# Interaction tower on one core: rotated copies of a field array, interleaved over partitions and loaded with one transfer of 128 partitions each

## The chip, the core and the metric

The kernel runs on one core of a Trainium2 chip. The metric is the device time of one execution in microseconds; the time before is the median of 3 runs.

## What is computed

A batch of 512 samples looks up one 64-wide row in each of 32 tables. Two "CIN" layers follow: each output row is a weighted sum of products of two field rows, taken elementwise over the 64 columns. Then come sums over the columns and a dense net of three layers.

```python
e = jnp.stack([tbl_0[ids[:, 0]], ..., tbl_31[ids[:, 31]]], axis=1)      # 512 x 32 x 64
def _cin_layer(h, h0, W, b):
    Wr = W.reshape(W.shape[0], Hn, Mn)
    x = jnp.einsum('bhd,bmd,ohm->bod', h, h0, Wr) + b[None, :, None]
    return jax.nn.relu(x)
x1 = _cin_layer(h0, h0, W1, b1)                  # 128 rows from 32 x 32 products
direct2 = _cin_layer(x1[:, :64], h0, W2, b2)     # 128 rows from 64 x 32 products
z = jnp.sum(jnp.concatenate([x1[:, 64:], direct2], axis=1), axis=-1)
h = jnp.concatenate([z, dense_ctx], axis=1)
h = jnp.maximum(h @ W_top1 + b_top1, 0.0)
h = jnp.maximum(h @ W_top2 + b_top2, 0.0)
y = h @ W_top3
```

## The kernel before

The batch is cut into 32 tiles of 16 samples (1024 columns: 16 samples by 64). Field rows lie on partitions. A product of all pairs of fields is made as a few elementwise products of a field array with *rotated* copies of itself: partition p of one array holds field p, partition p of the other the field p plus a shift. One 128-partition product with a rotated array is a *chunk*, and TensorE contracts the chunk's 128 partitions with a slice of the weights.

For each tile t:

- **POOL** gathers the table rows with four indirect DMAs (L171) into `fetched`, which has two buffers. It may refill a buffer when `spread_done` says that the tile two before has been stored from it (L164).
- **SP** stores the tile into a scratch in HBM, `embedded` (`spread`, L195 to L202): six DMAs from `SEGMENTS` (L24) write 120 rows of 4 KB, some fields several times, so that every rotated array is a run of consecutive rows. It waits for the six, then issues the loads: `load1` (L215) brings `unrot` (the field array), `rot8` (a copy shifted by 8 fields) and rotated arrays 0 to 3; `load2` (L236) brings rotated arrays 4 to 7. Each array is 128 partitions of 4 KB, 512 KB, and each is brought as two DMAs of 64 partitions (`halves`, L204), because the lower and the upper half take runs of rows that begin at different places. That is 6 stores and 20 loads a tile. `unrot` and `rot8` have a single buffer, so before `unrot` is loaded for tile t the queue waits until VectorE has made all layer-1 products of tile t-1 (L221 to L223). The eight rotated arrays have two buffers, freed by the second-layer chunks (L150, L231, L240).
- **DVE** makes four chunks of layer 1 (L290, `unrot` times rotated array), the product `unrot` times `rot8` (L284), the low part of that product (L297), and 16 chunks of layer 2 (L309, `hid` times rotated array), which go through 8 buffers (`plain2`).
- **PE** contracts: layer 1 (L471, then the middle product at L477), layer 2 (L490). At fp32 the trace counts two matmuls for each one in the code, so a chunk (two banks) is 4 matmuls in the trace.
- **ACT** rounds the middle product (L356), writes the hidden rows (L372) and takes sums (L381).

The middle product is contracted in one pass of a rounded type: partitions 0 to 63 of `middle` hold the rounded product, 64 to 127 what rounding lost, and `w1c_parts` holds a rounded weight on two quarters of the partitions and its low part on the other two.

The order of the first tiles is written out. SP (L248 to L254):

```python
            spread(0, 0, 0)
            load1(0, 0, 0)
            spread(1, 1, 0)
            load2(0, 0)
            load1(1, 1, 0)
            load2(1, 1)
            load(2, 0, 1)
```

PE runs layer 1 of tile 0, five chunks of layer 2 of tile 0, layer 1 of tile 1, and the other eleven chunks of tile 0 (L495 to L499). Then the loop goes: layer 1 of tile t+1, layer 2 of tile t. DVE puts the layer-1 products of tile 1 among the chunks of tile 0 after chunks 3 to 7, and those of tile t+2 among the chunks of tile t after chunks 10 to 15 (`START_LAYER1_AFTER`, `LAYER1_AFTER`), the middle product first.

Of the kernel before, what the change touches and what calls it, by code (L numbers as in the profile page):

```python
# [17 lines left out]
ROTS = FIELDS * HIDDEN // P // 2  # L18
CHUNKS1 = 4
CHUNKS2 = 2 * ROTS  # L20
HALF = P // 2
SHIFTS = (0, 1, 2, 3, 8, 9, 10, 11)

SEGMENTS = ((0, 24, 8), (8, 0, 32), (40, 0, 32), (72, 16, 16), (88, 0, 16), (104, 0, 16))  # L24
BACK_AT, PLAIN_AT, SHIFTED_AT, HALF_SHIFT = 0, 8, 40, 4
SCRATCH_ROWS = 120
MID_BACK = 8

# [18 lines left out]
def cin_tower(nc, tables, ids, bases, w1a, w1b, w1c, w1d, b1, w2, b2, dense_t, wa, wb, bt1, wt2, bt2, wt3, y):  # L47
# [4 lines left out]
    with ctx:  # L52
        def sb(name, shape, dt=F32):
            return ctx.enter_context(nc.sbuf_tensor(name, shape, dt))
# [4 lines left out]
        def sem(name):  # L59
            return ctx.enter_context(nc.semaphore(name))  # L60
# [8 lines left out]
        unrot = sb("unrot", [P, COLS])  # L69
        rot8 = sb("rot8", [P, COLS])  # L70
        rot = sb("rot", [P, 2, ROTS, COLS])
# [14 lines left out]
        wt3_sb = sb("wt3_sb", [P, TOP2 // P])  # L86
        w1d_sb = plain2[:, PLAIN2_SLOTS - 1, CHUNKS1 * P:(CHUNKS1 + 1) * P]
        w1b_sb = plain2[:, PLAIN2_SLOTS - 1, 0:CHUNKS1 * P].rearrange("p (j o) -> p j o", o=P)
# [34 lines left out]
        w1_ready = sem("w1_ready")  # L123
        w1c_summed = sem("w1c_summed")
        w1c_rounded = sem("w1c_rounded")
        plain1_ready = sem("plain1_ready")
# [27 lines left out]
        @block.gpsimd  # L154
        def _(pool):

            pool.wait_ge(ids_loaded, 32)
            nc.gpsimd.tensor_tensor(rows_sb[:], ids_sb[:], rows_sb[:], ALU.add).then_inc(rows_ready, 1)
            pool.wait_ge(rows_ready, 1)

            def rows_of(t, par, turn):

                if not (isinstance(turn, int) and turn == 0):
                    pool.wait_ge(spread_done[par], 16 * len(SEGMENTS) * turn)  # L164
                    pool.sem_inc(waits_passed, 1)
# [24 lines left out]

        @block.sync
        def _(sp):
            sp.dma_start(ids_sb[:], ids).then_inc(ids_loaded, 16)

            def spread(t, par, turn):  # L195

                sp.wait_ge(fetch_done[par], 16 * GATHERS * (turn + 1))
                for row, field, n in SEGMENTS:
                    dst = scratch[bass.ds(t, 1), row:row + n, :]
                    sp.dma_start(dst.rearrange("o m (s c) -> (o m) s c", s=PER_GATHER),  # L200
                                 fetched[field * PER_GATHER:(field + n) * PER_GATHER, par, :]
                                 ).then_inc(spread_done[par], 16)  # L202

            def halves(out, t, first_row, half_step, loaded):  # L204

                for half in range(2):
                    row = first_row + half * half_step
                    sp.dma_start(out[half * HALF:(half + 1) * HALF, :],  # L208
                                 scratch[bass.ds(t, 1), row:row + HALF, :].rearrange("o m c -> (o m) c")
                                 ).then_inc(loaded, 16)  # L210

            def shifted(t, par, j, loaded):
                halves(rot[:, par, j, :], t, SHIFTED_AT + SHIFTS[j], HALF_SHIFT, loaded)

            def load1(t, par, turn):  # L215

                sp.wait_ge(spread_done[par], 16 * len(SEGMENTS) * (turn + 1))
                sp.sem_inc(waits_passed, 1)
                if not (isinstance(t, int) and t == 0):

                    sp.wait_ge(plain1_ready, N1 * t)  # L221
                    sp.sem_inc(waits_passed, 1)
                    sp.wait_ge(mid_product_ready, t)  # L223
                halves(unrot, t, PLAIN_AT, 0, unrot_loaded[par])

                mid_last = isinstance(t, int) and t == 0
                if not mid_last:
                    halves(rot8, t, BACK_AT, 0, rot_a_loaded[par][CHUNKS1])
                for j in range(CHUNKS1):
                    if not (isinstance(t, int) and t < 2):  # L230
                        chunk_made(sp, t - 2, ROTS + j)  # L231
                    shifted(t, par, j, rot_a_loaded[par][j])
                if mid_last:
                    halves(rot8, t, BACK_AT, 0, rot_a_loaded[par][CHUNKS1])

            def load2(t, par):  # L236

                for j in range(CHUNKS1, ROTS):
                    if not (isinstance(t, int) and t < 2):
                        chunk_made(sp, t - 2, ROTS + j)  # L240
                    shifted(t, par, j, rot_b_loaded[par])

# [21 lines left out]
        def _(dve):  # L264

            dve.wait_ge(w1_loaded, 80)
            nc.vector.tensor_tensor(w1c_sb[:], w1c_sb[:], w1d_sb, ALU.add).then_inc(w1c_summed, 1)  # L267
            nc.vector.tensor_tensor(w1_sb[:], w1_sb[:], w1b_sb, ALU.add).then_inc(w1_ready, 1)

            dve.wait_ge(w1c_rounded, 1)  # L270
            for q in (1, 3):
                at = slice(q * QUAD, (q + 1) * QUAD)
                nc.vector.tensor_tensor(w1c_parts[at, :], w1c_sb[at, :], w1c_parts[at, :].bitcast(F32),
                                        ALU.subtract).then_inc(w1_ready, 1)

# [24 lines left out]
            def step(t, par, turn, first=False, layer1_too=True):  # L300

                for c in range(CHUNKS2):
# [36 lines left out]
        def _(act):  # L339
# [119 lines left out]
        def _(pe):  # L459
# [142 lines left out]
```

## Time and profile before

| | |
|---|---|
| median of 3 runs | 1183.59 us (1182.18 to 1184.41) |
| the profiled execution, its own time | 1183.22 us |
| its span, first to last instruction | 1181.4 us |
| mean granted TensorE clock | 0.994 of full speed |
| busy: PE, DVE, ACT, POOL | 1139.1, 819.4, 553.8, 129.4 us |
| DMA | 190.89 MB, 162 GB/s over the span |

The profile is of one execution. Busy time is the sum of an engine's instructions; the timelines give an engine's instructions in order of time, merged where they are alike, with the idle time before them and what ended it. The stretches of a window view give busy time within them.

### The profile page before, as it was taken

What the parts mean: (1) busy time and instruction counts of PE and PEld (TensorE: products, weight loads), DVE (VectorE), ACT (ScalarE), POOL (GpSimd) and SP (SyncE); (2) the same over time, 40 slices, a digit from 0 to 9 for tenths busy, and PEclk for the clock granted to TensorE, in tenths of its full rate; (3) what the DMA queues carried; (4) which work ended last, traced back from release to release, by engine and by line L of the source; (5) the groups of instructions that cost most, each with busy time, mean ns of one, the idle gap of its engine ahead of it and who ended that gap; (6) DMA issues with size and microseconds to landing.
All of it is one profiled execution on the core that took longest, in us unless ns stands there. A gap on an engine that the chain in (4) does not pass through costs nothing.

```text
span 1181.4 us, 13803 instructions
## 1 busy us (share of the span) xinstructions
PE 1139.1 (96%) x2660; PEld 506.7 (43%) x2660; DVE 819.4 (69%) x710; ACT 553.8 (47%) x2251; POOL 129.4 (11%) x165
## 2 busy tenths in 40 slices
PE   1779999999999999999999999999999999999999
PEld 0234444444444444444444444444444444444443
DVE  1658677886666787666778766678866667876660
ACT  0436454445455444545444545544454554445432
POOL 4111111100111110111110011111011111000000
PEclk9889999999999999999999999999999999999999
DMA  7999667877666786766687766678776668876010
GB/s 181 239 215 214 156 159 163 199 170 171 159 155 158 180 197 161 168 157 157 157 196 181 172 157 157 158 169 199 161 176 158 155 158 185 188 165 157 21 36 0
DMA packets 75981, 190.89 MB, mean 162 GB/s; under 512 B 16257, under 2 KB 32129, under 8 KB 75842
## 3 DMA queue, kind: packets, MB, share of 16 engines
q1 hardware_dynamic: 69778, 183.62, 66.6%
q0 software_dynamic: 4096, 4.20, 2.0%
q10 hardware_dynamic: 2096, 2.96, 0.8%
q14 instruction: 8, 0.07, 0.0%
q8 instruction: 3, 0.05, 0.0%
HBM read 174.99 MB, written 15.73 MB: 161 GB/s over the span
## 4 chain that ended last, share of the span: by engine, by line
PE 92%; DMA 3%; SPq 3%; issue 1%; ACT 0%; POOL 0%; DVE 0%; DVEq 0%; ACTq 0%; POOLq 0%
PE acc L490 72%; PE acc L471 17%; DMA embedded<-fetched 2%; SPq L208 2%; PE acc L477 1%; DMA rot<-embedded 1%; SPq L200 1%; PE hid L529 1%; POOL fetched L171 0%; ACT hid L372 0%; DMA fetched<-in_tables,rows_now 0%; DVE plain L309 0%; DMA rows_sb<-in_bases 0%; PE acc L524 0%; PE acc L535 0%
## 5 line engine op out<-in xcount | busy, mean ns | idle before, releaser
L490 PE MATMUL acc<-plain,w_sb 128*128 128x512 f32 x2048 | 890.4, 595 | 8.6 <-DVE plain L309 8.6
L309 DVE TENSOR_TENSOR plain<-hid,rot 128x1024 f32<-128x1024 f32 x512 | 605.5, 1217 | 286.0 <-PE acc L490 282.1
L490 PEld LDWEIGHTS acc<-plain,w_sb 128*128 128x128 f32 x2048 | 390.8, 191 | 490.3 <-issue 479.1
L381 ACT ACTIVATE acc<-acc,b_sb 64x64 f32<-64x64 f32 (+1 forms) x1008 | 290.9, 305 | 200.5 <-PE acc L490 199.6
L372 ACT ACTIVATE hid<-acc,b_sb 32x1024 f32<-32x1024 f32 (+1 forms) x192 | 205.9, 1073 | 337.8 <-DVE plain L309 249.8
L471 PE MATMUL acc<-plain,w_sb 128*128 128x512 f32 x512 | 227.9, 598 | 28.5 <-DVE plain L290 26.8
L381 ACT ACTIVATION_READ_ACCUMULATOR acc<-acc,b_sb (+2 forms) x1008 | 228.1, 226 | 0.4
L290 DVE TENSOR_TENSOR plain<-unrot,rot 128x1024 f32<-128x1024 f32 x128 | 155.3, 1213 | 19.9 <-DMA rot<-embedded 19.7
L471 PEld LDWEIGHTS acc<-plain,w_sb 128*128 128x128 f32 x512 | 97.6, 192 | 153.0 <-issue 147.8
L171 POOL DMA_INDIRECT fetched<-in_tables,rows_now x128 | 122.8, 959 | 57.2 <-issue 31.2
L166 POOL COPY rows_now<-rows_sb 128x4 int32 (+1 forms) x32 | 5.9, 186 | 810.0 <-DMA embedded<-fetched 810.0
L356 ACT ACTIVATE middle<-mid_product 128x1024 fp32r<-128x1024 f32 x32 | 33.9, 1060 | 47.5 <-DVE mid_product L284 47.5
L284 DVE TENSOR_TENSOR mid_product<-unrot,rot 128x1024 f32<-128x1024 f32 x32 | 38.9, 1215 | 17.0 <-issue 16.0
L297 DVE TENSOR_TENSOR middle<-mid_product,middle 64x1024 fp32r<-64x1024 f32 x32 | 39.1, 1222 | 2.1 <-ACT middle L356 1.1
L477 PE MATMUL acc<-middle,w1c_parts 128*128 128x512 f32 x64 | 32.5, 588 | 2.6 <-DVE middle L297 2.6
L477 PEld LDWEIGHTS acc<-middle,w1c_parts 128*128 128x128 f32 x64 | 12.1, 190 | 18.3 <-issue 14.8
L442 ACT ACTIVATE acc<-acc,b_sb 128x512 f32<-128x512 f32 x2 | 1.2, 657 | 24.3 <-PE acc L490 24.3
L333 DVE TENSOR_REDUCE zb<-acc 128x8 f32<-128x512 f32 x2 | 1.3, 686 | 15.0 <-ACT acc L442 15.0
L529 PE MATMUL hid<-plain,rot 128*128 128x512 f32 x16 | 7.0, 592 | 0.0
L267 DVE TENSOR_TENSOR w1c_sb<-w1c_sb,plain 128x128 f32<-128x128 f32 x1 | 0.3, 292 | 7.3 <-DMA b_sb<-in_b 7.3
L529 PEld LDWEIGHTS hid<-plain,rot 128*128 128x128 f32 x16 | 3.0, 190 | 3.8 <-issue 3.8
L453 ACT ACTIVATE plain<-hid,bt_sb 128x512 f32<-128x512 f32 x2 | 1.4, 687 | 5.5 <-PE hid L529 5.5
(22 smaller groups left out, 19.7 us busy)
## 6 DMA issues: line engine op xcount, KB each, us to landing
rot<-embedded SPq DMA_DIRECT2D x576, 256.0 KB, 4.9
unrot<-embedded SPq DMA_DIRECT2D x64, 256.0 KB, 3.8
embedded<-fetched SPq DMA_DIRECT2D x64, 128.0 KB, 4.5
embedded<-fetched SPq DMA_DIRECT2D x96, 64.0 KB, 3.6
fetched<-in_tables,rows_now POOLq DMA_INDIRECT x128, 4.2
w_sb<-in_w ACTq DMA_DIRECT2D x1, 1024.0 KB, 5.4
embedded<-fetched SPq DMA_DIRECT2D x32, 32.0 KB, 5.0
rot<-in_wt ACTq DMA_DIRECT2D x1, 512.0 KB, 4.8
```

What stands on the lines that cost most here:

```text
L171: nc.gpsimd.indirect_dma_start(out=fetched[:, par, g * DIM:(g + 1) * DIM], out_offset=None, in_=tables, in_offset=bass.IndirectOffsetOnAxi ...
L208: sp.dma_start(out[half * HALF:(half + 1) * HALF, :], scratch[bass.ds(t, 1), row:row + HALF, :].rearrange("o m c -> (o m) c")).then_inc(lo ...
L284: nc.vector.tensor_tensor(mid_product[:], unrot[:], rot8[:], ALU.mult).then_inc(mid_product_ready, 1)
L290: nc.vector.tensor_tensor(plain1[:, j, :], unrot[:], rot[:, par, j, :], ALU.mult).then_inc(plain1_ready, 1)
L297: nc.vector.tensor_tensor(middle[at, :], mid_product[at, :], middle[at, :].bitcast(F32), ALU.subtract).then_inc(middle_ready, 1)
L309: nc.vector.tensor_tensor(plain2[:, c % PLAIN2_SLOTS, :], hid[:, arr, :], rot[:, par, j, :], ALU.mult).then_inc(plain2_ready, 1)
L356: nc.scalar.activation(middle[:], mid_product[:], ACT.Copy).then_inc(mid_hi_ready, 1)
L372: done = nc.scalar.activation(hid[dst:dst + rows, arr, :], acc1[src:src + rows, :], ACT.Relu, bias=b1_sb[src:src + rows, :])
L381: done = nc.scalar.activation(acc[rows, at], acc[rows, at], ACT.Relu, bias=bias[rows, :], accum_out=sums[rows, bass.ds(t * SAMPLES + n, 1)])
L471: done = nc.tensor.matmul(acc1[:, at], w1_sb[:, j, :], plain1[:, j, at], start=(j == 0), stop=False)
L477: done = nc.tensor.matmul(acc1[:, at], w1c_parts[:], middle[:, at], start=False, stop=True)
L490: done = nc.tensor.matmul(acc[:, at], w2_sb[:, c, :], plain2[:, c % PLAIN2_SLOTS, at], start=(c == 0), stop=(c == CHUNKS2 - 1))
```

## The change

The scratch holds the 32 fields twice, one copy after the other: 64 rows a tile, written by two DMAs of 128 KB. An array's partition 4f + c (f a field, c one of four copies) now takes scratch row f + first + c times a step. The step is 0 for `unrot` and for `rot16` (which replaces `rot8`; its shift is 16), and 4 for the rotated arrays, so that the four copies of array j hold the shifts j, j+4, j+8 and j+12. Each array is one DMA of 128 partitions whose source is walked as 32 by 4 rows. Hidden rows are placed by the same lines as before, and the weights are laid out on the host to match. The middle weights are prepared in another way: `w1d` has a buffer of its own, `w1c` and `w1d` are both rounded on ACT, and DVE takes the low part of `w1d` and adds the two.

```diff
-SHIFTS = (0, 1, 2, 3, 8, 9, 10, 11)
-
-SEGMENTS = ((0, 24, 8), (8, 0, 32), (40, 0, 32), (72, 16, 16), (88, 0, 16), (104, 0, 16))
-BACK_AT, PLAIN_AT, SHIFTED_AT, HALF_SHIFT = 0, 8, 40, 4
-SCRATCH_ROWS = 120
-MID_BACK = 8
+COPIES = P // FIELDS
+SCRATCH_ROWS = 2 * FIELDS
+MID_SHIFT = FIELDS // 2
...
-                    pool.wait_ge(spread_done[par], 16 * len(SEGMENTS) * turn)
+                    pool.wait_ge(spread_done[par], 32 * turn)
...
-                for row, field, n in SEGMENTS:
-                    dst = scratch[bass.ds(t, 1), row:row + n, :]
+                for copy in range(2):
+                    dst = scratch[bass.ds(t, 1), copy * FIELDS:(copy + 1) * FIELDS, :]
                     sp.dma_start(dst.rearrange("o m (s c) -> (o m) s c", s=PER_GATHER),
-                                 fetched[field * PER_GATHER:(field + n) * PER_GATHER, par, :]
-                                 ).then_inc(spread_done[par], 16)
...
+                                 fetched[:, par, :]).then_inc(spread_done[par], 16)
+
+            def fields_from(t, first, copy_step):
+
+                rows = scratch[bass.ds(t, 1), first:first + FIELDS, :].rearrange("o m c -> (o m) c")
+                return bass.AP(tensor=rows.tensor, offset=rows.offset,
+                               ap=[[COLS, FIELDS], [copy_step * COLS, COPIES], [1, COLS]])
...
-                halves(unrot, t, PLAIN_AT, 0, unrot_loaded[par])
+                sp.dma_start(unrot[:], fields_from(t, 0, 0)).then_inc(unrot_loaded[par], 16)
...
-                    halves(rot8, t, BACK_AT, 0, rot_a_loaded[par][CHUNKS1])
+                    sp.dma_start(rot16[:], fields_from(t, MID_SHIFT, 0)).then_inc(rot_a_loaded[par][CHUNKS1], 16)
...
-                    shifted(t, par, j, rot_a_loaded[par][j])
+                    sp.dma_start(rot[:, par, j, :], fields_from(t, j, CHUNKS1)).then_inc(rot_a_loaded[par][j], 16)
...
-            nc.vector.tensor_tensor(w1c_sb[:], w1c_sb[:], w1d_sb, ALU.add).then_inc(w1c_summed, 1)
             nc.vector.tensor_tensor(w1_sb[:], w1_sb[:], w1b_sb, ALU.add).then_inc(w1_ready, 1)
 
-            dve.wait_ge(w1c_rounded, 1)
-            for q in (1, 3):
...
+            dve.wait_ge(mid_weights_rounded, 2)
+            nc.vector.tensor_tensor(w1d_sb[:], w1d_sb[:], w1d_hi[:].bitcast(F32),
+                                    ALU.subtract).then_inc(mid_weights_low, 1)
+            dve.wait_ge(mid_weights_low, 1)
+            nc.vector.tensor_tensor(w1c_parts[:], w1c_parts[:].bitcast(F32), w1d_sb[:], ALU.add).then_inc(w1_ready, 1)
...
+            nc.scalar.activation(w1c_parts[:], w1c_sb[:], ACT.Copy).then_inc(mid_weights_rounded, 1)
+            nc.scalar.activation(w1d_hi[:], w1d_sb[:], ACT.Copy).then_inc(mid_weights_rounded, 1)
```

On SP, from the first store to the loads of tile 1, the queue held before (the shape is partitions by elements; `embedded<-fetched` are the stores):

```order
L200 DMA embedded<-fetched 32x256
L200 DMA embedded<-fetched 128x256 x2
L200 DMA embedded<-fetched 64x256 x3
L208 DMA unrot<-embedded 64x1024 x2
L208 DMA rot<-embedded 64x1024 x10
L200 DMA embedded<-fetched 32x256
L200 DMA embedded<-fetched 128x256 x2
L200 DMA embedded<-fetched 64x256 x3
L208 DMA rot<-embedded 64x1024 x8
L208 DMA unrot<-embedded 64x1024 x2
L208 DMA rot<-embedded 64x1024 x18
```

and after the change:

```order
L197 DMA embedded<-fetched 128x256 x2
L215 DMA unrot<-embedded 128x1x1024
L223 DMA rot<-embedded 128x1x1024 x4
L225 DMA rot<-embedded 128x1x1024
L197 DMA embedded<-fetched 128x256 x2
L232 DMA rot<-embedded 128x1x1024 x4
L215 DMA unrot<-embedded 128x1x1024
L219 DMA rot<-embedded 128x1x1024
L223 DMA rot<-embedded 128x1x1024 x4
L232 DMA rot<-embedded 128x1x1024 x4
```

The order of the arrays is the same; 26 DMAs a tile have become 12, and nothing has moved past anything else.

On DVE, from the weights to the first chunks of layer 2, there stood before:

```order
L267 TENSOR_TENSOR w1c_sb<-w1c_sb,plain 128x128
L268 TENSOR_TENSOR w_sb<-w_sb,plain 128x512
L273 TENSOR_TENSOR w1c_parts<-w1c_sb,w1c_parts 32x128 x2
L290 TENSOR_TENSOR plain<-unrot,rot 128x1024 x4
L284 TENSOR_TENSOR mid_product<-unrot,rot 128x1024
L297 TENSOR_TENSOR middle<-mid_product,middle 64x1024
L309 TENSOR_TENSOR plain<-hid,rot 128x1024 x4
```

and now stands:

```order
L258 TENSOR_TENSOR w_sb<-w_sb,plain 128x512
L261 TENSOR_TENSOR w1d_sb<-w1d_sb,w1d_hi 128x128
L264 TENSOR_TENSOR w1c_parts<-w1c_parts,w1d_sb 128x128
L280 TENSOR_TENSOR plain<-unrot,rot 128x1024 x4
L274 TENSOR_TENSOR mid_product<-unrot,rot 128x1024
L287 TENSOR_TENSOR middle<-mid_product,middle 64x1024
L299 TENSOR_TENSOR plain<-hid,rot 128x1024 x4
```

Only the preparation of the weights differs, ahead of the first product; the products keep their order and shapes.

## Rows read from the trace of the kernel before

**Rows 1.** The page: busy time of each engine.

```profile
PE 1139.1 (96%) x2660; PEld 506.7 (43%) x2660; DVE 819.4 (69%) x710; ACT 553.8 (47%) x2251; POOL 129.4 (11%) x165
```

**Rows 2.** Timeline of PE, first 110 us: start us, busy us, what [idle before <- releaser].

```profile
24.88 9.34 PE L471 MATMUL acc<-plain,w_sb 128*128 128x512 f32 x16 [24.88 <-DVE plain L290]
36.86 0.73 PE L477 MATMUL acc<-middle,w1c_parts 128*128 128x512 f32 x2 [2.64 <-DVE middle L297]
41.20 9.68 PE L490 MATMUL acc<-plain,w_sb 128*128 128x512 f32 x16 [3.60 <-DVE plain L309]
...
53.10 3.60 PE L471 MATMUL acc<-plain,w_sb 128*128 128x512 f32 x8
...
62.88 10.46 PE L490 MATMUL acc<-plain,w_sb 128*128 128x512 f32 x24
77.89 11.83 PE L490 MATMUL acc<-plain,w_sb 128*128 128x512 f32 x20 [4.55 <-DVE plain L309]
91.41 7.13 PE L471 MATMUL acc<-plain,w_sb 128*128 128x512 f32 x16 [1.68 <-ACT hid L372]
...
98.84 11.75 PE L490 MATMUL acc<-plain,w_sb 128*128 128x512 f32 x27
```

**Rows 3.** Stretches: length, busy of PE, PEld, DVE, ACT, POOL; PEclk, DMA share, GB/s.

```profile
41.20:45.00 3.80, 3.80 (x5) 1.74 (x6) 3.24 (x3) 3.74 (x8) 0.21 (x1) 0.50 1.06 233
50.00:55.00 5.00, 4.59 (x12) 1.81 (x11) 5.00 (x6) 1.06 (x1) 0.00 (x0) 1.00 1.04 230
98.80:1164.70 1065.90, 1065.90 (x2512) 476.96 (x2511) 767.58 (x662) 515.64 (x2129) 106.42 (x133) 1.00 0.69 160
```

**Rows 4.** Timeline of SP's queue, first 120 us: start us, us of issuing, what.

```profile
11.41 3.17 SPq L200 DMA_DIRECT2D embedded<-fetched  x6
16.13 1.15 SPq L208 DMA_DIRECT2D unrot<-embedded  x2
...
23.74 3.35 SPq L200 DMA_DIRECT2D embedded<-fetched  x6
...
34.85 1.10 SPq L208 DMA_DIRECT2D unrot<-embedded  x2
...
47.51 4.59 SPq L200 DMA_DIRECT2D embedded<-fetched  x6
68.06 1.14 SPq L208 DMA_DIRECT2D unrot<-embedded  x2
```

**Rows 5.** Chain of waits up to 30 us: start us, us, what.

```profile
13.98 2.06 DMA embedded<-fetched
```

**Rows 6.** Timeline of DVE, first 110 us, columns as in rows 2.

```profile
23.51 1.23 DVE L290 TENSOR_TENSOR plain<-unrot,rot 128x1024 f32<-128x1024 f32 x1 [14.68 <-DMA rot<-embedded]
25.83 1.23 DVE L290 TENSOR_TENSOR plain<-unrot,rot 128x1024 f32<-128x1024 f32 x1 [1.10 <-DMA rot<-embedded]
...
33.23 1.23 DVE L284 TENSOR_TENSOR mid_product<-unrot,rot 128x1024 f32<-128x1024 f32 x1 [1.05 <-DMA rot<-embedded]
...
39.83 4.62 DVE L309 TENSOR_TENSOR plain<-hid,rot 128x1024 f32<-128x1024 f32 x4 [3.02 <-ACT hid L372]
48.87 1.22 DVE L284 TENSOR_TENSOR mid_product<-unrot,rot 128x1024 f32<-128x1024 f32 x1 [4.43 <-issue]
...
59.32 1.21 DVE L290 TENSOR_TENSOR plain<-unrot,rot 128x1024 f32<-128x1024 f32 x1
...
75.48 1.22 DVE L284 TENSOR_TENSOR mid_product<-unrot,rot 128x1024 f32<-128x1024 f32 x1 [11.56 <-issue]
```

**Rows 7.** DMA view, whole run: queues (packets, MB, share), then one issue.

```profile
q1 hardware_dynamic: 69778, 183.62, 66.6%
q0 software_dynamic: 4096, 4.20, 2.0%
q10 hardware_dynamic: 2096, 2.96, 0.8%
...
w_sb<-in_w ACTq DMA_DIRECT2D x1, 1024.0 KB, 5.4
```

**Rows 8.** DMA view, 4 to 10 us: GB/s in 40 slices of 0.15 us.

```profile
GB/s 304 331 277 168 158 270 117 161 55 164 55 219 0 382 273 382 328 328 437 382 382 382 382 328 328 382 219 164 110 110 97 301 178 109 123 219 55 109 55 69
```

More of the change, by code:

```diff
@@ L20 @@
 CHUNKS2 = 2 * ROTS
-HALF = P // 2
-SHIFTS = (0, 1, 2, 3, 8, 9, 10, 11)
-SEGMENTS = ((0, 24, 8), (8, 0, 32), (40, 0, 32), (72, 16, 16), (88, 0, 16), (104, 0, 16))
-BACK_AT, PLAIN_AT, SHIFTED_AT, HALF_SHIFT = 0, 8, 40, 4
-SCRATCH_ROWS = 120
-MID_BACK = 8
+COPIES = P // FIELDS
+SCRATCH_ROWS = 2 * FIELDS
+MID_SHIFT = FIELDS // 2
 PLAIN1_SLOTS = CHUNKS1
@@ L69, in cin_tower @@
         unrot = sb("unrot", [P, COLS])
-        rot8 = sb("rot8", [P, COLS])
+        rot16 = sb("rot16", [P, COLS])
         rot = sb("rot", [P, 2, ROTS, COLS])
@@ L77, in cin_tower @@
         w1c_sb = sb("w1c_sb", [P, P])
+        w1d_sb = sb("w1d_sb", [P, P])
+        w1d_hi = sb("w1d_hi", [P, P], F32R)
         w1c_parts = sb("w1c_parts", [P, P], F32R)
@@ L86, in cin_tower @@
         wt3_sb = sb("wt3_sb", [P, TOP2 // P])
-        w1d_sb = plain2[:, PLAIN2_SLOTS - 1, CHUNKS1 * P:(CHUNKS1 + 1) * P]
         w1b_sb = plain2[:, PLAIN2_SLOTS - 1, 0:CHUNKS1 * P].rearrange("p (j o) -> p j o", o=P)
@@ L123, in cin_tower @@
         w1_ready = sem("w1_ready")
-        w1c_summed = sem("w1c_summed")
-        w1c_rounded = sem("w1c_rounded")
+        mid_weights_rounded = sem("mid_weights_rounded")
+        mid_weights_low = sem("mid_weights_low")
         plain1_ready = sem("plain1_ready")
@@ L197, in spread @@
                 sp.wait_ge(fetch_done[par], 16 * GATHERS * (turn + 1))
-                for row, field, n in SEGMENTS:
-                    dst = scratch[bass.ds(t, 1), row:row + n, :]
+                for copy in range(2):
+                    dst = scratch[bass.ds(t, 1), copy * FIELDS:(copy + 1) * FIELDS, :]
                     sp.dma_start(dst.rearrange("o m (s c) -> (o m) s c", s=PER_GATHER),
-                                 fetched[field * PER_GATHER:(field + n) * PER_GATHER, par, :]
-                                 ).then_inc(spread_done[par], 16)
[L204 to L213, printed above, removed]
+                                 fetched[:, par, :]).then_inc(spread_done[par], 16)
[3 more added lines that the diff above has]
+                               ap=[[COLS, FIELDS], [copy_step * COLS, COPIES], [1, COLS]])
             def load1(t, par, turn):
-                sp.wait_ge(spread_done[par], 16 * len(SEGMENTS) * (turn + 1))
+                sp.wait_ge(spread_done[par], 32 * (turn + 1))
                 sp.sem_inc(waits_passed, 1)
@@ L231, in load1 @@
                         chunk_made(sp, t - 2, ROTS + j)
-                    shifted(t, par, j, rot_a_loaded[par][j])
+                    sp.dma_start(rot[:, par, j, :], fields_from(t, j, CHUNKS1)).then_inc(rot_a_loaded[par][j], 16)
                 if mid_last:
-                    halves(rot8, t, BACK_AT, 0, rot_a_loaded[par][CHUNKS1])
+                    sp.dma_start(rot16[:], fields_from(t, MID_SHIFT, 0)).then_inc(rot_a_loaded[par][CHUNKS1], 16)
             def load2(t, par):
@@ L240, in load2 @@
                         chunk_made(sp, t - 2, ROTS + j)
-                    shifted(t, par, j, rot_b_loaded[par])
+                    sp.dma_start(rot[:, par, j, :], fields_from(t, j, CHUNKS1)).then_inc(rot_b_loaded[par], 16)
             def load(t, par, turn):
@@ L266, in _ @@
             dve.wait_ge(w1_loaded, 80)
-            nc.vector.tensor_tensor(w1c_sb[:], w1c_sb[:], w1d_sb, ALU.add).then_inc(w1c_summed, 1)
             nc.vector.tensor_tensor(w1_sb[:], w1_sb[:], w1b_sb, ALU.add).then_inc(w1_ready, 1)
-            dve.wait_ge(w1c_rounded, 1)
-            for q in (1, 3):
-                at = slice(q * QUAD, (q + 1) * QUAD)
-                nc.vector.tensor_tensor(w1c_parts[at, :], w1c_sb[at, :], w1c_parts[at, :].bitcast(F32),
-                                        ALU.subtract).then_inc(w1_ready, 1)
+            dve.wait_ge(mid_weights_rounded, 2)
[3 more added lines that the diff above has]
+            nc.vector.tensor_tensor(w1c_parts[:], w1c_parts[:].bitcast(F32), w1d_sb[:], ALU.add).then_inc(w1_ready, 1)
             def layer1(t, par, turn, j, first=False):
                 if j in (0, CHUNKS1):
-                    dve.wait_ge(unrot_loaded[par], 32 * (turn + 1))
+                    dve.wait_ge(unrot_loaded[par], 16 * (turn + 1))
                 if j == CHUNKS1:
-                    dve.wait_ge(rot_a_loaded[par][j], 32 * (turn + 1))
+                    dve.wait_ge(rot_a_loaded[par][j], 16 * (turn + 1))
                     if not first:
                         dve.wait_ge(middle_ready, t)
-                    nc.vector.tensor_tensor(mid_product[:], unrot[:], rot8[:],
+                    nc.vector.tensor_tensor(mid_product[:], unrot[:], rot16[:],
                                             ALU.mult).then_inc(mid_product_ready, 1)
                 else:
-                    dve.wait_ge(rot_a_loaded[par][j], 32 * (turn + 1))
+                    dve.wait_ge(rot_a_loaded[par][j], 16 * (turn + 1))
                     if not first:
@@ L306, in step @@
                     if c == CHUNKS1:
-                        dve.wait_ge(rot_b_loaded[par], 32 * (ROTS - CHUNKS1) * (turn + 1))
+                        dve.wait_ge(rot_b_loaded[par], 16 * (ROTS - CHUNKS1) * (turn + 1))
                     dve.wait_ge(plain2_free, N2 * t + c + 1)
@@ L343, in _ @@
             act.dma_start(w1c_sb[:], w1c).then_inc(w1_loaded, 16)
-            act.dma_start(w1d_sb, w1d).then_inc(w1_loaded, 16)
+            act.dma_start(w1d_sb[:], w1d).then_inc(w1_loaded, 16)
             act.dma_start(b1_sb[:], b1).then_inc(w1_loaded, 16)
@@ L347, in _ @@
             act.dma_start(b2_sb[:], b2).then_inc(w2_loaded, 16)
-            act.wait_ge(w1c_summed, 1)
-            nc.scalar.activation(w1c_parts[:], w1c_sb[:], ACT.Copy).then_inc(w1c_rounded, 1)
+            act.wait_ge(w1_loaded, 80)
+            nc.scalar.activation(w1c_parts[:], w1c_sb[:], ACT.Copy).then_inc(mid_weights_rounded, 1)
+            nc.scalar.activation(w1d_hi[:], w1d_sb[:], ACT.Copy).then_inc(mid_weights_rounded, 1)
             def round1(t, first=False):
@@ L492, in layer2 @@
                     done.then_inc(plain2_free, 1)
-            pe.wait_ge(w1_ready, 3)
+            pe.wait_ge(w1_ready, 2)
             layer1(0, first=True)
@@ L551 @@
     bases = np.broadcast_to(starts[:, None, None], (FIELDS, PER_GATHER, TILES * GATHERS)).reshape(P, -1)
-    q, p = np.repeat(np.arange(4), QUAD), np.tile(np.arange(QUAD), 4)
-    at = np.arange(P)[:, None] % HALF + HALF_SHIFT * (np.arange(P)[:, None] // HALF) + np.array(SHIFTS)[None, :]
-    other = (at + 16 * (at // QUAD)) % FIELDS
+    p = np.arange(P)
+    base, copy = p // COPIES, p % COPIES
+    other = (base[:, None] + CHUNKS1 * copy[:, None] + np.arange(ROTS)[None, :]) % FIELDS
     w1 = x["L0_rec_W1"].reshape(P, FIELDS, FIELDS)
-    w1a = w1[:, p[:, None], other[:, :CHUNKS1]].transpose(1, 2, 0)
-    w1b = w1[:, other[:, :CHUNKS1], p[:, None]].transpose(1, 2, 0).copy()
-    w1b[(other[:, :CHUNKS1] - p[:, None]) % (FIELDS // 2) == 0] = 0
-    back = (p - MID_BACK) % FIELDS
-    w1c, w1d = w1[:, p, back].T, w1[:, back, p].T
+    w1a = w1[:, base[:, None], other[:, :CHUNKS1]].transpose(1, 2, 0)
+    w1b = w1[:, other[:, :CHUNKS1], base[:, None]].transpose(1, 2, 0).copy()
+    w1b[(other[:, :CHUNKS1] - base[:, None]) % FIELDS == 0] = 0
+    low, high = base % MID_SHIFT, base % MID_SHIFT + MID_SHIFT
+    mid = np.where(copy < 2, w1[:, low, high], w1[:, high, low]).T
+    w1c, w1d = np.where(copy[:, None] % 2 == 0, mid, 0), np.where(copy[:, None] % 2 == 1, mid, 0)
     w2 = x["L0_rec_W2"].reshape(P, HIDDEN, FIELDS)
     arr = np.arange(2)[None, :, None]
-    hidden = p[:, None, None] + QUAD * ((q[:, None, None] + arr) % 2) + 0 * other[:, None, :]
+    hidden = (p[:, None, None] + QUAD * arr) % HIDDEN + 0 * other[:, None, :]
     w2 = w2[:, hidden, other[:, None, :] + 0 * arr].reshape(P, P, CHUNKS2).transpose(1, 2, 0)
```

## The prediction

> **What bounds the kernel now.** I read the page first, for who is busy: PE, 1139.1 of 1181.4 us [rows 1]. Only 42.3 us of the span are PE idle, so what remains to be won is either there or in slow matmuls. Next the timeline of PE, for where that idle time lies [rows 2]. PE starts at 24.88 us, waits 2.64, 3.60 and 4.55 us for VectorE and 1.68 us for ScalarE, and begins the second layer of tile 1 at 98.84 us. From 98.80 to 1164.70 us it is busy 1065.90 of 1065.90 us, at full clock, with the DMA engines 0.69 busy [rows 3]. So nothing that the change does to transfers can shorten that stretch; there it can only do harm. The work ahead of 98.84 us is one second layer (64 matmuls in the trace) and three first layers. At the pace of 24 matmuls in 10.46 us [rows 2] a matmul is 0.436 us, and a first layer is 7.43 us (91.41 to 98.84). That makes 27.9 + 22.3 = 50.2 us of work in 98.84 us, so the start loses some 49 us.
>
> What it loses them to is in the timelines of VectorE and SP. VectorE waits for loaded arrays: the first product starts at 23.51 us, the next ones come no faster than data, the middle product of tile 0 at 33.23 us, that of tile 1 at 48.87 us after 4.43 us idle, that of tile 2 at 75.48 us after 11.56 us idle [rows 6]. The label "issue" on the last two is no evidence of another cause: each of these needs `unrot` of its tile, which SP issued at 34.85 and 68.06 us [rows 4]. From 50 to 55 us the DMA engines are fully busy and move only 230 GB/s [rows 3]. A transfer of 512 KB thus takes about (33.23 - 25.83)/3 = **2.47 us** [rows 6] (three arrays: rotated 2, rotated 3, `rot8`), or 212 GB/s. Call this time B.
>
> **What B becomes.** This is the one large unknown. Every load behind that figure is a transfer of 64 partitions. The weights, loaded with 128 partitions each, moved at 382 GB/s in most slices of their burst, 437 at the peak [rows 8]. Over the whole run ScalarE's queue (q10) moved 2.96 MB in 0.8% of the time of 16 engines, which is 313 GB/s while busy; SP's (q1) 183.62 MB in 66.6%, or 233 GB/s [rows 7]. Packets of q10 are the smaller ones, so packet size doesn't explain it; the span of partitions does. At 382 GB/s B is 1.37, and I take **1.4 us**. Bounds: 1.2 us by the peak; from above 1.67 us, since the 1024 KB of weights landed in 5.4 us [rows 7], less 2.06 us from issue to landing of a 64 KB transfer [rows 5], for two arrays' worth.
>
> The Trainium skill ("SBUF — State Buffer", section "Door 1: The DMA port swizzle") says that 64 partitions reach 8 of 16 ports, 218 GB/s against 436, and that two transfers on the two halves gain 6% over one. Its figures would make B 2.4 before (the rows agree) and 1.2 after, the lower bound here. Against the change speaks "DMA: Bandwidth & Descriptors" (section "Specifications"), with 358 GB/s from HBM for one core: by it B is 1.46 us and the gain about 0.4 us less. The slices at 382 GB/s disagree with it.
>
> **The change part by part, as a chain through the start.**
>
> 1. *Stores of tile 0.* Six DMAs from 11.41 us, the last issued at 13.98 and landed 2.06 us later [rows 4, 5]. Now two, half a microsecond each: the second starts near 11.9, and as it is twice as large I give it 2.5 us. Loads can start at 14.4 instead of 16.13: -1.7.
> 2. *First product.* It came 7.38 us after the first load was issued (16.13 to 23.51), of which two arrays are 4.94, so latency is 2.44. Now 14.4 + 2.44 + 2.8 = 19.6. PE follows 1.37 us later [rows 2, 6], at 21.0: -3.9.
> 3. *Middle product of tile 0*: four arrays later, 19.6 + 5.6 = 25.2 instead of 33.23: **-8.0**. (VectorE needs 1.23 us a product, less than B, and SP some 0.6 us an issue; neither limits.) Chunks of layer 2 start at 31.8, PE's at 33.2. The rounding chain between (33.23 to 41.20) stays.
> 4. *Middle product of tile 1.* VectorE is ready at 31.8 + 4.6 = 36.4. In the queue stand tile 0's arrays until about 25, the two stores (0.7 us), rotated arrays 4 to 7 (to 31.3), then `unrot` and `rot16` of tile 1 (34.1, plus landing). They are there in time: the wait of 4.43 us goes, and the shift is 48.87 - 36.4 = **-12.4**.
> 5. *PE.* Twenty matmuls from 33.2 last 11.9 us as they do now (41.20 to 53.10), because the clock stands at 0.50 after the idle 3.60 us [rows 3] and that idle time stays. Then layer 1 of tile 1, 7.4 us if its products are there (the last one is, at 60.5 - 12.4 = 48.1). PE reaches chunk 5 at 52.5 instead of 62.88: -10.4.
> 6. *Middle product of tile 2.* Ten arrays of tile 1 keep the queue until 31.3 + 14 = 45.3, the stores of tile 2 land near 47.3. `unrot` has a single buffer, so its load now waits for VectorE at 48.1 rather than for data. 48.2 + 2.44 + 2.8 = 53.4 instead of 75.48: **-22**. The wait shrinks from 11.56 to about 2 us. This single buffer is what is late next.
> 7. *PE again.* Chunks 5 to 15 take 44 x 0.436 = 19.2 us, to 71.7. Chunk 11, made right after the middle product, is there at 55.8 and wanted at 62.9; so neither the 4.55 us idle nor the second stretch of slow clock behind it (20 matmuls in 11.83 us, against 8.7 at the full pace) need occur. Layer 1 of tile 2 ends at 79.1 instead of 98.84: **-19.7**.
>
> *Nothing for the rest.* The new preparation of weights is one activation and one 128x128 operation more, under a microsecond, ahead of a first product for which VectorE waits 14.68 us [rows 6]; with step 2 still more than 10. Halving SP's issues (26 to 12 a tile) and cutting the scratch from 120 to 64 rows hides behind PE after 98.84 us. If that cover were gone, the stores would give back 0.6 us a tile. Matmuls keep count and shape, and the tail is untouched.
>
> The sum: the profiled execution's own time is 1183.22 us, less 19.7 is 1163.5. The median of the runs is 0.37 above it, so **1163.9 us**. The same chain with B = 1.2 gives -20.9 (1162.7). With B = 1.67 the queue reaches tile 2's stores only at 52.8, its middle product comes at 58.6, and PE then waits for the hidden rows of tile 1: -16.9 (1166.7). The clock at the start can add or take 3 us.
>
> **The rivals.**
>
> *A. B doesn't change.* The halves may not be the cause: all loads of q1 also read a small stretch of HBM, which weights don't, and rows can't separate the two. Or the source, walked as 32 by 4 rows, may be dealt to the engines so that two still write the same port. Then 1.7 us at the first stores and 0.6 us at each of the two next are all that comes: -2.9, **1180.7 us**. Against it: the 64 rows that a load reads are no fewer bytes than a slice of the weights, and the one difference that every slow transfer shares and no fast one has is the span of 64 partitions [rows 7, 8]. A case between (B of 1.7 to 2.4) gives 1167 to 1180.
>
> *B. Slower: the same rows read four times.* `unrot` and `rot16` now read 32 rows four times each, and all ten arrays lie in 64 rows. If such reads collide at HBM, B rises. A tile takes PE 27.4 + 7.4 = 34.8 us; ten arrays, the stores (0.7) and the gathers (q0, 2.0% [rows 7], 0.7 us a tile) must fit in. From **B = 3.3 us** on DMA is the bound. At 3.7, a tile is 38.4 us, 3.6 more for 30 tiles: about 1290 us. For it speaks that the sharing is stronger than before; against, that fields were doubled before too, and that nothing in the profile shows it.
>
> **How the numbers follow.** The forecast 0.77, A 0.14, the case between 0.05, B 0.04. The range takes the forecast's bounds with the clock (1159.5 below) and most of the case between: 1159.5 to 1174. A difference under 0.2% (2.4 us) can't be told from none; A lies just beyond it, so half of A goes to "same": faster 0.89, same 0.07, slower 0.04.
>
> **What would show it.** PE's first matmul near 21 us; VectorE's middle products near 25, 36 and 53; one clock drop in the first 100 us, not two; the second layer of tile 1 at 79; PE without idle time after it; 350 GB/s or more in the stretches where the DMA engines are fully busy, and their share after 100 us near 0.4. Wrong if those stretches still show 230 GB/s (A), or if PE waits for VectorE in the loop (B).

## The result and the profile after

The changed kernel takes **1163.25 us** (median of 4 runs, 1162.53 to 1165.11) against 1183.1 us before (4 runs, 1182.18 to 1184.41). The ratio is 0.9834, 95% interval 0.9817 to 0.9851: 1.66% faster, well clear of the 0.2% that a measurement can tell. The forecast was 1163.9 us.

The page of the changed kernel, on who is busy and what the queues did:

```profile
span 1160.7 us, 12655 instructions
...
PE 1133.0 (98%) x2660; PEld 505.5 (44%) x2660; DVE 819.0 (71%) x709; ACT 554.2 (48%) x2252; POOL 130.1 (11%) x165
...
PEclk9999999999999999999999999999999999999999
...
q1 hardware_dynamic: 55442, 176.25, 46.3%
...
HBM read 174.99 MB, written 8.39 MB: 158 GB/s over the span
```

PE is still the bound, with 27.7 us idle instead of 42.3 [rows 1]. SP's queue needs 46.3% of the 16 engines' time instead of 66.6% [rows 7], for 4% fewer bytes. So each byte became cheaper. The timeline of PE, to be read against [rows 2]:

```profile
21.43 8.74 PE L462 MATMUL acc<-plain,w_sb 128*128 128x512 f32 x16 [21.43 <-DVE plain L280]
30.07 0.73 PE L468 MATMUL acc<-middle,w1c_parts 128*128 128x512 f32 x2
34.41 10.52 PE L481 MATMUL acc<-plain,w_sb 128*128 128x512 f32 x20 [3.61 <-DVE plain L299]
44.77 7.03 PE L462 MATMUL acc<-plain,w_sb 128*128 128x512 f32 x16
...
52.10 19.05 PE L481 MATMUL acc<-plain,w_sb 128*128 128x512 f32 x44
70.98 7.03 PE L462 MATMUL acc<-plain,w_sb 128*128 128x512 f32 x16
...
78.31 27.20 PE L481 MATMUL acc<-plain,w_sb 128*128 128x512 f32 x63
```

Only two waits are left, 21.43 us ahead of the first matmul and 3.61 us for the first hidden rows. The waits of 2.64, 4.55 and 1.68 us are gone, and the second layer of tile 1 begins at 78.31 instead of 98.84 us: 20.5 us of the 20.7 that the span lost. VectorE, against [rows 6]:

```profile
20.05 1.23 DVE L280 TENSOR_TENSOR plain<-unrot,rot 128x1024 f32<-128x1024 f32 x1 [12.48 <-DMA rot<-embedded]
21.88 1.23 DVE L280 TENSOR_TENSOR plain<-unrot,rot 128x1024 f32<-128x1024 f32 x1 [0.60 <-DMA rot<-embedded]
23.49 1.23 DVE L280 TENSOR_TENSOR plain<-unrot,rot 128x1024 f32<-128x1024 f32 x1 [0.38 <-DMA rot<-embedded]
25.18 1.23 DVE L280 TENSOR_TENSOR plain<-unrot,rot 128x1024 f32<-128x1024 f32 x1 [0.47 <-DMA rot<-embedded]
26.44 1.23 DVE L274 TENSOR_TENSOR mid_product<-unrot,rot 128x1024 f32<-128x1024 f32 x1
...
37.57 1.22 DVE L274 TENSOR_TENSOR mid_product<-unrot,rot 128x1024 f32<-128x1024 f32 x1
...
49.15 3.48 DVE L299 TENSOR_TENSOR plain<-hid,rot 128x1024 f32<-128x1024 f32 x3
55.20 1.23 DVE L274 TENSOR_TENSOR mid_product<-unrot,rot 128x1024 f32<-128x1024 f32 x1 [2.57 <-issue]
```

The middle products of tiles 0, 1 and 2 start at 26.44, 37.57 and 55.20 us; before, at 33.23, 48.87 and 75.48. Two stretches with the DMA engines full, and the loop (columns as in [rows 3]):

```profile
25.00:30.00 5.00, 5.00 (x13) 1.95 (x11) 3.66 (x3) 1.06 (x1) 1.69 (x3) 1.00 1.05 420
30.00:35.00 5.00, 1.39 (x5) 0.68 (x5) 1.98 (x3) 4.11 (x4) 2.71 (x3) 1.00 1.02 397
80.00:1146.00 1066.00, 1065.65 (x2511) 476.47 (x2509) 769.14 (x664) 515.52 (x2130) 103.47 (x130) 1.00 0.47 153
```

With the engines fully busy they move 397 to 420 GB/s, where it was 230 [rows 3]. In the loop PE is busy 1065.65 of 1066 us, as before, and the DMA share is 0.47 instead of 0.69: the faster loads have no taker there. SP's queue, against [rows 4]:

```profile
11.18 0.81 SPq L197 DMA_DIRECT2D embedded<-fetched  x2
13.90 0.64 SPq L215 DMA_DIRECT2D unrot<-embedded  x1
...
19.29 0.81 SPq L197 DMA_DIRECT2D embedded<-fetched  x2
...
27.70 0.53 SPq L215 DMA_DIRECT2D unrot<-embedded  x1
...
34.09 1.06 SPq L197 DMA_DIRECT2D embedded<-fetched  x2
49.33 0.55 SPq L215 DMA_DIRECT2D unrot<-embedded  x1
```

### The profile page after: what moved, and what is told of

The parts are those of the page before. It is cut to its first block, busy times and chain, and to the rows that moved or that the text cites. A ratio compares the mean times of both kernels' runs of the same rounds, so it can differ in the third digit from the quotient of the medians.

```text
span 1160.7 us, 12655 instructions
## 1 busy us (share of the span) xinstructions
PE 1133.0 (98%) x2660; PEld 505.5 (44%) x2660; DVE 819.0 (71%) x709; ACT 554.2 (48%) x2252; POOL 130.1 (11%) x165
## 3 DMA queue, kind: packets, MB, share of 16 engines
q1 hardware_dynamic: 55442, 176.25, 46.3%
## 4 chain that ended last, share of the span: by engine, by line
PE 97%; DMA 1%; POOL 0%; ACT 0%; DVE 0%; issue 0%; SPq 0%; DVEq 0%; ACTq 0%; POOLq 0%
PE acc L481 76%; PE acc L462 19%; PE acc L468 1%; PE hid L520 1%; DMA rot<-embedded 0%; POOL fetched L168 0%; DMA fetched<-in_tables,rows_now 0%; DMA rows_sb<-in_bases 0%; DMA embedded<-fetched 0%; ACT hid L363 0%; PE acc L515 0%; PE acc L526 0%; PE acc L503 0%; PE hid L515 0%; DVE plain L299 0%
```

## The experiments

Three theories stood at the start. **S**: the span of partitions of a load sets its time B. **C**: the count of DMAs. **R**: what is stored, and how small a piece of HBM is read. Each ratio is to the kernel before, run on the same chip.

### 1. Half-span loads, all else as changed

```diff
-sp.dma_start(rot[:, par, j, :], fields_from(t, j, CHUNKS1))
+for half in range(2):
+    row = first + half * FIELDS // 2
+    ...  ap=[[COLS, FIELDS // 2], [copy_step * COLS, COPIES], [1, COLS]]
+    sp.dma_start(out[half * P // 2:(half + 1) * P // 2], src)
```

> The changed kernel with every load cut into two transfers of 64 partitions (0 to 63, 64 to 127): same scratch, same source rows, same two stores, 22 DMAs a tile instead of 12. Theory S (the span of partitions sets B): B goes back to about 2.5 us, PE begins layer 2 of tile 1 near 95 us, two clock drops; 1180 us (before less the 2.9 us of the stores), 1177 to 1182. Theory R (fewer rows stored and a smaller stretch of HBM read): no change, 1163 us. Theory C (count of DMAs): slower, as by S, and the next run tells the two apart.

Measured: 1177.04 us, ratio 0.9945 (0.9928 to 0.9961). Same rows, same stores, 13.8 us slower than the changed kernel (13.1 by the two ratios). Two stretches of this run with the DMA engines full:

```profile
25.00:30.00 5.00, 5.00 (x9) 1.99 (x8) 2.54 (x3) 0.00 (x0) 0.00 (x0) 1.00 1.05 235
50.00:55.00 5.00, 5.00 (x13) 2.15 (x12) 4.94 (x6) 0.00 (x0) 0.00 (x0) 1.00 1.02 238
```

and the timeline of its PE:

```profile
23.44 9.31 PE L471 MATMUL acc<-plain,w_sb 128*128 128x512 f32 x16 [23.44 <-DVE plain L289]
...
39.23 11.66 PE L490 MATMUL acc<-plain,w_sb 128*128 128x512 f32 x20 [3.61 <-DVE plain L308]
...
73.22 11.74 PE L490 MATMUL acc<-plain,w_sb 128*128 128x512 f32 x20 [3.28 <-DVE plain L308]
...
93.15 12.18 PE L490 MATMUL acc<-plain,w_sb 128*128 128x512 f32 x28
```

The rate at full DMA falls from 420 and 397 to 235 and 238 GB/s, the wait of VectorE's making (3.28 us at 73.22) is back, and the second layer of tile 1 begins at 93.15 us. R is out as the main cause. But 1177 is the low end of what S expected, and 1180 was its middle; that gap is taken up below.

### 2. The same number of DMAs, full span

```diff
+for half in range(2):
+    at = slice(half * COLS // 2, (half + 1) * COLS // 2)
+    ...  ap=[[COLS, FIELDS], [copy_step * COLS, COPIES], [1, COLS // 2]]
+    sp.dma_start(out[:, at], src)
```

> The changed kernel with every load cut into two transfers of 128 partitions by 512 elements: also 22 DMAs a tile, packets of 2 KB. Theory S: B stays at 1.3 to 1.5 us, 1163 to 1166 us (half the bytes a packet may cost a little). Theory C: about 1180 us, as with the halves.

Measured: 1163.58 us, ratio 0.9829 (0.9813 to 0.9845), the changed kernel's time.

```profile
25.00:30.00 5.00, 5.00 (x10) 2.14 (x9) 3.42 (x4) 1.06 (x1) 1.47 (x2) 1.00 1.05 397
35.00:40.00 5.00, 3.88 (x9) 1.82 (x10) 5.00 (x5) 4.92 (x10) 0.00 (x0) 1.00 1.05 374
```

With 22 DMAs a tile and packets half as long the engines still move 374 to 397 GB/s. C is out, and with run 1 this settles it: the span makes most of the rate. In the profiled execution PE begins the second layer of tile 1 at 80.43 us instead of 78.31, but over the runs the two kernels can't be told apart.

### 3. The stores of before

```diff
-for copy in range(2):
-    dst = scratch[bass.ds(t, 1), copy * FIELDS:(copy + 1) * FIELDS, :]
+for row, field, n in ((0, 0, 32), (32, 0, 32), (64, 24, 8), (72, 16, 16), (88, 0, 16), (104, 0, 16)):
+    dst = scratch[bass.ds(t, 1), row:row + n, :]
```

> The changed kernel with the stores of before: six DMAs and 120 rows a tile, four of them to rows that nothing reads, and all six waited for. My step 1 and rival A's sum: +1.7 us at the first tile, and at most 0.6 us at each of the two next where VectorE waits: 1165 to 1166 us. Theory R: most of the gain goes, over 1172 us.

Measured: 1166.91 us, ratio 0.9864 (0.9847 to 0.988): +3.7 us, more than the 2.9 at which I had put all three tiles together. SP's queue in this run:

```profile
11.09 3.19 SPq L198 DMA_DIRECT2D embedded<-fetched  x6
16.07 0.64 SPq L217 DMA_DIRECT2D unrot<-embedded  x1
...
20.01 4.64 SPq L198 DMA_DIRECT2D embedded<-fetched  x6
...
30.34 0.54 SPq L217 DMA_DIRECT2D unrot<-embedded  x1
```

VectorE's middle product of tile 0:

```profile
28.61 1.23 DVE L276 TENSOR_TENSOR mid_product<-unrot,rot 128x1024 f32<-128x1024 f32 x1
```

PE's matmuls:

```profile
22.98 10.06 PE L464 MATMUL acc<-plain,w_sb 128*128 128x512 f32 x16 [22.98 <-DVE plain L282]
...
37.12 11.54 PE L483 MATMUL acc<-plain,w_sb 128*128 128x512 f32 x20 [3.61 <-DVE plain L301]
...
82.04 23.34 PE L483 MATMUL acc<-plain,w_sb 128*128 128x512 f32 x54
```

And a stretch in which the granted clock is down:

```profile
35.00:40.00 5.00, 2.88 (x4) 1.36 (x5) 4.25 (x4) 4.94 (x5) 1.46 (x2) 0.58 1.03 393
```

The first load is issued at 16.07 instead of 13.90, 2.2 us later where I had 1.7, and the middle product of tile 0 is as much later (28.61 after 26.44). PE's first 16 matmuls take 10.06 us instead of 8.74, and its second layer begins 2.7 us later (37.12 after 34.41). The 20 matmuls behind it take 11.54 us instead of 10.52, with a mean granted clock of 0.58 from 35 to 40 us where the changed kernel has 0.66. After that PE waits for nothing in either kernel, and stays 3.7 us behind (82.04 after 78.31). So in this trace 2.2 us are the first set of stores, and 1.5 us are slower matmuls; whether those belong to the stores or to this execution isn't shown. The second set of six takes SP from 20.01 to 24.65, and tile 1's loads start 2.6 us later, at 30.34 instead of 27.70, but nothing on PE's path waits for them: the 0.6 us that I had priced for each of the next two tiles doesn't appear.

### 4. One transfer of 128 partitions in the old layout

```diff
-for half in range(2): ...
-    sp.dma_start(out[half * HALF:(half + 1) * HALF, :], scratch[..., row:row + HALF, :])
+src = bass.AP(..., ap=[[half_step * COLS, 2], [COLS, HALF], [1, COLS]])
+sp.dma_start(out, src)
```

> The kernel before with each pair of halves issued as one DMA, whose source is walked as 2 by 64 rows: 128 partitions, same bytes and rows. If one transfer of 128 partitions is all that matters: 1163 to 1168 us. 
Measured: 3428.37 us (one execution). A stretch of it:

```profile
25.00:30.00 5.00, 0.00 (x0) 0.00 (x0) 0.00 (x0) 0.00 (x0) 0.00 (x0) 1.00 0.13 53
```

and, in its timeline, VectorE waiting for the arrays:

```profile
49.57 1.22 DVE L289 TENSOR_TENSOR plain<-unrot,rot 128x1024 f32<-128x1024 f32 x1 [8.73 <-DMA rot<-embedded]
59.59 1.22 DVE L289 TENSOR_TENSOR plain<-unrot,rot 128x1024 f32<-128x1024 f32 x1 [8.80 <-DMA rot<-embedded]
```

The DMA share is 0.13, which is two engines of 16, at 53 GB/s, and an array takes 10 us. One transfer of 128 partitions is not enough: a source walked as 2 by 64 rows leaves 14 engines out, one walked as 32 by 4 uses all. The interleaving of rows over partitions is what makes the single transfer worth having here. This is what the Trainium skill ("DMA: Bandwidth & Descriptors", "Why a DMA increments its semaphore by 16 and not by 1") states: the number of engines is the largest up to 16 that divides the outermost count of both sides. The trace agrees, for 2 and for 32.

### 5. Every load reads 32 rows four times

```diff
-fields_from(t, j, CHUNKS1)
+fields_from(t, j, 0)
```

> The changed kernel with the step between the four copies set to 0 for the rotated arrays too, so that all ten loads read 32 rows four times each. It changes the computation: copies hold the same shift, so most field pairs are not formed; work and bytes are the same. If reading the same rows again costs nothing (the forecast): 1163 us, B 1.3 to 1.6. By rival B, repeats collide: B well above the 1.3 to 1.6 us of the changed kernel, a later start, and over 1200 us if B passes 3.3.

Measured: 1163.84 us, ratio 0.984 (0.9823 to 0.9857), no difference. Array j now reads rows j to j+31 four times each, as `unrot` and `rot16` read theirs already, so that all ten lie in 48 rows. From 25 to 35 us the engines moved 415 and 403 GB/s. Rereading a row costs nothing here; rival B has no ground.

### 6. Two buffers for the field array

```diff
-unrot = sb("unrot", [P, COLS])
+unrot = sb("unrot", [P, 2, COLS])
...
-sp.wait_ge(plain1_ready, N1 * t)
+sp.wait_ge(plain1_ready, N1 * (t - 1))
```

> The changed kernel with a second buffer for the field array and the array shifted by 16, so that their loads no longer wait for the layer-1 products of the tile before. My theory: VectorE's 2.57 us of waiting before the middle product of tile 2 goes or shrinks, PE doesn't notice since its chunks are made ahead: 1163 us, within 2.4. Rival: that single buffer bounds the start, and 2 to 3 us come off.

Measured: 1163.55 us, ratio 0.9833 (0.9816 to 0.9849). VectorE's wait of 2.57 us ahead of tile 2 is gone, its middle product comes at 53.50 us, and PE's only waits are still the first one (22.72 us here) and 3.61 us. The single buffer is late, but PE never waits for it.

### 7. Half-span loads in the loop only

```diff
+(bring_columns if isinstance(t, int) and t < 3 else bring_halves)(out, t, first, copy_step, loaded)
```

> The changed kernel with full-span loads (two of 512 columns each) for tiles 0 to 2 and half-span loads for tiles 3 to 31. My theory: all the gain lies in the written-out start, the loop hides B = 2.5 as it did before: 1163 to 1165 us, DMA share in the loop back near 0.65. Rival: half-span loads cost in the loop too, and part of the way to the 1177 us of the halves run is seen.

Measured: 1164.51 us, ratio 0.9837 (0.9821 to 0.9854). The first three tiles are loaded as in run 2, whose ratio this one's interval holds.

```profile
100.00:1140.00 1040.00, 1040.00 (x2451) 465.41 (x2451) 751.42 (x649) 504.46 (x2092) 103.47 (x130) 1.00 0.64 153
```

From tile 3 on the loads are as slow as in run 1, the DMA share is 0.64, and PE is busy 1040 of 1040 us. So of the 13.8 us of run 1 nearly all, 12.5, arise in the first three tiles.

### 8. Both parts taken back

Runs 1 and 3 together: half-span loads and six stores.

> The changed kernel with both parts taken back: half-span loads and the six stores of before, with the new layout of rows and weights. If the two parts are the whole of the change: the time of the kernel before, 1181 to 1184 us. If something third (the weights, the addresses) carries part of it: under 1180 us.

Measured: 1180.05 us (10 runs, 1177.41 to 1183.96), ratio 0.9971 (0.9956 to 0.9986). That is neither answer quite: 3 to 4 us are carried by something third. Its stretch from 50 to 60 us shows where:

```profile
50.00:60.00 10.00, 9.13 (x23) 3.91 (x21) 9.94 (x10) 0.00 (x0) 0.00 (x0) 1.00 1.04 254
```

254 GB/s, with loads of the same span, size and count as the kernel before, which has 229 in the same stretch:

```profile
50.00:60.00 10.00, 8.28 (x19) 2.88 (x17) 9.94 (x10) 1.06 (x1) 0.00 (x0) 1.00 1.04 229
```

The two halves are walked differently at the source: 16 by 4 rows here, a run of 64 there.

### 9 and 10. Which part of the source

Run 8 again, with each half load's source a run of 64 rows (9), and with 16 groups of 4 rows, none repeated (10):

```diff
-ap=[[COLS, FIELDS // 2], [copy_step * COLS, COPIES], [1, COLS]]
+ap=[[COLS, P // 2], [1, COLS]]                               # 9
+ap=[[5 * COLS, FIELDS // 2], [COLS, COPIES], [1, COLS]]      # 10
```

> The run with both parts taken back (half-span loads, six stores; 1180.05 us) with each half load's source a run of 64 consecutive rows, as in the kernel before, instead of 16 by 4 rows. It changes the computation: arrays hold other rows than the products need; work and bytes are the same. Question: where do its last 3.4 us against the kernel before come from? Theory W (how a half load's source is walked): back to the kernel before, about 1183.5 us, and 230 GB/s at full DMA from 50 to 60 us. Theory X (weights, anything else in the new layout): 1180 us and 253 GB/s, as without this edit.

> As the run before, but the source is 16 by 4 rows of which none repeats (groups of four rows, five rows apart). It changes the computation in the same way. If the walk as 16 by 4 is what counts: 1180 us and 250 GB/s. If it was the repeated rows: 1183.5 us and 230 GB/s.

Measured: 1183.54 us, ratio 1.0005 (0.9997 to 1.0014), for the run of 64; 1180.09 us, ratio 0.9979 (0.996 to 0.9997), for the 16 by 4. The stretch from 50 to 60 us in run 9:

```profile
50.00:60.00 10.00, 7.87 (x18) 2.83 (x16) 9.94 (x10) 1.06 (x1) 0.00 (x0) 1.00 1.04 229
```

and in run 10:

```profile
50.00:60.00 10.00, 8.34 (x21) 3.52 (x20) 9.94 (x9) 0.59 (x1) 0.00 (x0) 1.00 1.03 265
```

229 against 265 GB/s. The walk accounts for the third part, repetition of rows doesn't, and with run 9 the time of the kernel before is restored: nothing that these runs can tell is left for weights or placement. Against the kernel before the interval of run 10 is the widest of all, but its 12 times (up to 1181.92 us) all lie below the 11 of run 9 (from 1182.48), so the walk shows in the time too, with 3.5 us between the medians. The profile of run 10 is of its fastest execution (1176.17 us), so its 265 GB/s may be a little high. One of the 23 times of the kernel before in this series is 1171.84 us, 9.6 below the next; no profile of it is kept, and it stays unexplained.

Why a 16 by 4 walk is faster was not tried and is open. Nor is the walk the whole of it: run 1 walks its halves in the same way and moves less, 238 GB/s from 50 to 55 us and then

```profile
55.00:60.00 5.00, 3.85 (x11) 1.71 (x10) 5.00 (x5) 0.32 (x1) 0.00 (x0) 1.00 1.05 245
```

It differs from run 8 in its stores and in the distance between tiles in the scratch (64 rows instead of 120). Which of the two costs the 10 GB/s or so was not tried.

## Why the prediction was right

In ratios to the kernel before, the change goes in three steps: 0.9971 (half loads walked as 16 by 4), 0.9945 (two stores instead of six), 0.9834 (full span). Of 1183.1 us that makes 3.4, 3.1 and 13.1 us. The last of them is the mechanism that the prediction rested on. That the forecast of 1163.9 us lies within 1 us of the time is in part luck, since errors of more than a microsecond cancel in step 5.

1. *Stores.* First load at 14.4 forecast, 13.90 measured. The part was put at 2.9 us (1.7, 0.6 and 0.6) and measures 3.1 to 3.7, by the side from which it is taken away. Its parts don't bear this out: in run 3 the first set is worth 2.2 us, the other two nothing, and slower matmuls make up the rest.
2. *First product.* 19.6 forecast, 20.05 measured; PE 21.0 and 21.43. The two arrays took 6.15 us from the first issue, not 5.24.
3. *B.* The term 1.4 us was too low here: the four products of tile 0 start 1.83, 1.61 and 1.69 us apart, a mean of 1.71, which is above the upper bound of 1.67, and the middle product came at 26.44, not 25.2. Tile 1's stores and a gather share the engines then, and from 20 to 25 us the whole rate was 356 GB/s. From 25 us on 397 to 420 GB/s make B 1.25 to 1.32 (an estimate, as if all bytes were those of the loads), which is inside the bounds. Of the two figures of the Trainium skill, the 358 GB/s ceiling from HBM ("DMA: Bandwidth & Descriptors", "Specifications") doesn't hold for this lone core, and 436 GB/s at 16 ports ("SBUF — State Buffer", "Door 1: The DMA port swizzle") fits the 420 seen. Its 218 GB/s at 8 ports, with the 6% for two halves that the same page of the Trainium skill gives in its section "Can I just issue two DMAs to hit both halves?", makes 231 GB/s, an estimate: the 229 to 230 of the kernel before fits it, the 254 and 265 of runs 8 and 10 are above it.
4. *Middle product of tile 1.* 36.4 forecast, 37.57 measured, without a wait, as said.
5. *PE.* Its first second-layer chunk came at 34.41 (33.2), chunk 5 at 52.10 (52.5). The later start was made up because the 20 matmuls took 10.5 us instead of 11.9: the clock was below full for a shorter time. The prediction had carried the 11.9 us over because the idle 3.60 us before them stays; that inference doesn't hold, since behind the same idle time they took 8.82 us in run 2 and 11.54 in run 3. That this made up for the 1.2 us is luck.
6. *Middle product of tile 2.* 53.4 forecast, 55.20 measured. The load of the field array did wait for VectorE's product, issued 49.33 against 48.2; run 6 shows that PE is indifferent to it.
7. *PE again.* 78.31 against 79.1, with no idle time and one clock drop. The DMA share behind it is 0.47, where "near 0.4" was said.

Nothing for the rest: borne out by run 7. Rival A (B unchanged, 1180.7 us) is refuted by 397 to 420 GB/s; its doubt about an untested source shape was the right one to have, though for another reason than it gave: run 4 shows a shape that leaves 14 engines idle. Rival B is refuted by run 5. What I did not have was the third part: the price B = 2.47 was booked wholly to the span of partitions, while 0.2 to 0.3 of it belongs to how the half loads' source is walked (an estimate: 512 KB at 229 against 254 and 265 GB/s).

## What to carry to other kernels

Load arrays with all 128 partitions in one transfer, and write the source so that its outermost count is a multiple of 16 (a count of 2 used two engines, one of 32 all): the same bytes went at 53, 229 and 420 GB/s by these two things alone. Before counting on it, find who waits for data. Here a rate about 1.7 times as high (run 1 against the changed kernel) was worth 1.1% of the time, nearly all of it in the first three tiles, because the loop's loads were hidden already. And when an edit bundles several things, take all of them back at once too: the remainder of 3 us showed a cause that single reversals had not.

## What the hardware showed that I had not expected

- Half loads of equal size, span and count move 229 GB/s from a run of 64 rows and 254 to 265 GB/s from 16 by 4 rows (runs 8 to 10). With 64 instead of 120 rows a tile stored, the same 16 by 4 halves move 238 to 245 (run 1, 50 to 60 us).
- Packets of 2 KB instead of 4 KB cost little: 374 to 397 GB/s against 397 to 420 (run 2).
- Ten loads that each read 32 rows four times cost nothing extra: 403 to 415 GB/s (run 5).
- The granted clock after the same idle 3.60 us differs from run to run. In the kernel before it stood at 0.50 of full (the lower of its two levels, 1.2 of 2.4 GHz) from 41.2 to 45 us [rows 3]. The stretch from 35 to 40 us of the changed kernel reads:

```profile
35.00:40.00 5.00, 5.00 (x9) 2.03 (x8) 5.00 (x6) 4.94 (x20) 0.00 (x0) 0.66 1.04 401
```

In run 2, where the same stretch has 1.00 (shown with that run), the clock didn't fall at all, and 20 matmuls took 8.82 us instead of 10.52. In both kernels PE had been idle for the same 3.6 us just before. Why one fell and the other didn't is open; the 20 matmuls behind it took 8.82 to 11.9 us, so it moves the start by up to 3 us, as much as some of the effects above.
